# DLRM tower: ten tables by one-hot products instead of nine, two examples to a Gram product, and a last unit of 64 examples

### What is the reference?

```python
e = jnp.stack([tbl_f[ids[:, f]] for f in range(26)], axis=1)      # rows: 12500, 125000, 1000 or 1250
combined = jnp.concatenate([dense[:, None, :], e], axis=1)         # [512, 27, 128]
inter = jnp.einsum('bfd,bgd->bfg', combined, combined)             # 27x27 Gram matrix per example
z = jnp.concatenate([dense, inter[:, TRIU_I, TRIU_J]], axis=1)     # 351 pairs
h = jnp.concatenate([z, dense], axis=1)                            # 607
h = jnp.maximum(h @ W_top1 + b_top1, 0.0)                          # 512
h = jnp.maximum(h @ W_top2 + b_top2, 0.0)                          # 256
y = h @ W_top3                                                     # [512, 1]
```

### What was edited?

Table 10 moves from the gathered to the looked-up tables. The looked-up ones use three pairs of PSUM banks, and the last six are done two tables to a one-hot instruction of 1024 columns; ids of the looked-up tables are loaded as int16. `RAWS` and `SPLITS` grow from 3 and 2 to 5 and 4, and the weights and scratch tensors now lie in the raw table buffers. The first three tiles have 16 gathers each; for the last 128 examples four tables are concatenated to one source, and each gather takes 32 examples of four tables, so that the quarters of this tile come in order: 64 gathers in all. `rows` is a ring of five groups. POOL waits for steps of TensorE (`GATHER_AFTER`) and for the ring. A Gram product takes two examples (59 weight columns, 54 moving columns; the cross blocks are not used), and a Gram unit is 64 examples, so there are eight. The MLP runs in batches of 128, 128, 128, 64 and 64; products of 64 columns are issued in two halves of the output rows. The last unit is transposed, picked, turned and multiplied chunk by chunk.

```diff
-SMALL = [4, 6, 11, 13, 17, 20, 25, 7, 8]
+SMALL = [4, 7, 6, 11, 13, 17, 20, 25, 8, 10]
...
+QUADS = [GATHERED[i:i + 4] for i in range(0, len(GATHERED), 4)]
+QUARTER = B // (4 * TILES)
+LAST_TILE = TILES - 1
+GROUPS = [[(t, 4 * i + j) for j in range(4)] for t in range(LAST_TILE) for i in range(4)]
+GROUPS += [[(r, i) for i in range(4)] for r in range(3)] + [[(3, i) for i in range(3)], [(3, 3)]]
+GROUPS_BEFORE = [4 * t for t in range(TILES)] + [len(GROUPS)]
...
+HALF = B // (2 * TILES)
+UNITS = B // HALF
+BATCHES = [(0, P), (P, P), (2 * P, P), (3 * P, HALF), (3 * P + HALF, HALF)]
...
-    RAWS, SPLITS, HOTS, ACT_HOTS = 3, 2, 6, 3
-    HALVED = 2
-    WARM_UPS = 10
+    RAWS, SPLITS, HOTS, ACT_HOTS = 5, 4, 5, 2
+    LOOKS = [(k, k + 1) for k in range(4)] + [(k, k + 2) for k in range(4, K, 2)]
+    SINGLES = 4
+    FIRST_PARTS = [(0, 2), (2, 4), (4, 8)]
+    ROW_GROUPS = 5
+    HALVED = (1, 2, 3, 4, 5)
+    WARM_UPS = 13
     WEIGHT_LOADS = 6
+    ID_LOADS = [(0, 1), (1, 2), (2, 4), (4, 6), (6, 8), (8, K)]
...
+        ids_rep = sb("ids_rep", [P, K, B], i16)
...
-        feat = sb("feat", [D, B, NF])
+        feat = sb("feat", [D, B, SQ])
...
+        def look_banks(pair):
+            return [mlp_ps[:, :, :].rearrange("p a n -> p (a n)"), gram_b, gram_a][(LAST_PAIR - pair) % 3]
...
+        ACT_AT = [(7,), (3, 6, 9), (3, 7), (3, 7)]
+        ACT_AT += [tuple(range(chunks(k0) - (2 if chunks(k0) == MAX_CHUNKS else 1), chunks(k0))) for k0, k1 in LOOKS[SINGLES:]]
+        DVE_AT = [[c for c in range(chunks(k0)) if c not in ACT_AT[u]] for u, (k0, k1) in enumerate(LOOKS)]
+        HOTS_BEFORE = [sum(len(d) for d in DVE_AT[:u]) for u in range(N_LOOKS + 1)]
...
+        EARLY = [[], [], [], [0, 1], [2], [3], [4, 5]]
+        DENSE_AFTER = 5
...
+        STEPS = rows_until(7) + gram_pieces(0, 0, 1) + gram_pieces(1, 0, 1) + [("dense", 0)] + rows_until(8)
+        STEPS += [("pairs", 0)] + gram_pieces(2, 0, 1) + [("pairs", 1)] + gram_pieces(3, 0, 1) + [("dense", 1)]
+        STEPS += rows_until(9) + [("pairs", 2)] + hidden1_pieces(0, 0, 1) + rows_until(10)
+        STEPS += hidden1_pieces(0, 1, 2) + [("pairs", 3)] + hidden1_pieces(0, 2, 4) + hidden1_pieces(1, 0, 1)
+        STEPS += rows_until(11) + [("hidden2", 0)] + hidden1_pieces(1, 1, 3) + [("output", 0)] + rows_until(12)
+        STEPS += [("dense", 2)] + hidden1_pieces(1, 3, 4) + gram_pieces(4, 0, 1) + gram_pieces(5, 0, 1)
+        STEPS += rows_until(13) + [("hidden2", 1), ("pairs", 4), ("output", 1), ("pairs", 5)]
+        STEPS += hidden1_pieces(2, 0, 2) + rows_until(14) + hidden1_pieces(2, 2, 4) + gram_pieces(6, 0, 1)
+        STEPS += rows_until(15) + [("dense", 3), ("hidden2", 2), ("pairs", 6)] + gram_pieces(7, 0, 1)
+        STEPS += rows_until(16) + hidden1_pieces(3, 0, 2) + rows_until(17) + hidden1_pieces(3, 2, 4)
+        STEPS += gram_pieces(7, 1, 2)
+        STEPS += [("output", 2), ("hidden2", 3), ("last_dense", 4), ("wrap", 7), ("pairs", 7), ("output", 3), ("finish", 4)]
...
+        GATHER_AFTER = {37: ("gram", 0), 39: ("gram", 1), 41: ("gram", 2), 43: ("gram", 3), 44: ("pairs", 1),
+                        48: ("pairs", 3), 50: ("rows", 10), 52: ("hidden2", 0), 53: ("hidden1", 1), 55: ("gram", 4),
+                        57: ("gram", 5), 59: ("hidden2", 1), 60: ("pairs", 5), 61: ("rows", 13), 63: ("hidden1", 2)}
...
+            number = 0
+            for n, group in enumerate(GROUPS):
+                if n >= ROW_GROUPS:
+                    pool.wait_ge(turn_done, JOB["rows", n - ROW_GROUPS] + 1)
+                if n == GROUPS_BEFORE[LAST_TILE]:
+                    pool.wait_ge(quad_done, 1)
+                for slot, (a, i) in enumerate(group):
+                    if number in GATHER_AFTER:
+                        step, m = GATHER_AFTER[number]
+                        if step == "gram":
+                            pool.wait_ge(gram_done, m + 1)
+                        elif step == "hidden1":
+                            pool.wait_ge(h1_done, m + 1)
+                        elif step == "hidden2":
+                            pool.wait_ge(h2_done, m + 1)
+                        else:
+                            pool.wait_ge(turn_done, JOB[step, m] + 1)
+                    number += 1
+                    place = rows[:, n % ROW_GROUPS, slot, :]
+                    if n < GROUPS_BEFORE[LAST_TILE]:
+                        tab = GATHERED[i]
+                        nc.gpsimd.indirect_dma_start(
+                            place, None, tables[tab][:, :],
+                            bass.IndirectOffsetOnAxis(ap=idx[:, a, tab:tab + 1].bitcast(u32), axis=0),
+                        ).then_inc(rows_in[n], 16)
+                    else:
+                        nc.gpsimd.indirect_dma_start(
+                            place, None, quads[i][:, :],
+                            bass.IndirectOffsetOnAxis(ap=idx_quad[:, a, i:i + 1].bitcast(u32), axis=0),
+                        ).then_inc(rows_in[n], 16)
...
+            def product(k, c, part, columns):
+                first, last = part is hi and c == 0, part is lo and c == chunks(k) - 1
+                return nc.tensor.matmul(look_banks(k // 2)[:, k % 2 * B:(k % 2 + 1) * B],
+                                        part[:, k % SPLITS, c * D:(c + 1) * D], columns, start=first, stop=last)
...
+                starts = [w0 // D for w0, w1 in parts(k0)]
+                for c in range(chunks(k0)):
+                    if c in starts:
+                        pe.wait_ge(lo_done, SPLIT[k1 - 1, starts.index(c)])
+                    columns, used = one_hot(u, c)
+                    for k in range(k0, k1):
+                        product(k, c, hi, columns[:, (k - k0) * B:(k - k0 + 1) * B])
+                        done = product(k, c, lo, columns[:, (k - k0) * B:(k - k0 + 1) * B])
...
+            def gram(u, piece):
+                if u >= UNITS - 2:
+                    needed = [GROUPS_BEFORE[LAST_TILE] + 1, GROUPS_BEFORE[LAST_TILE] + 2, len(GROUPS) - 1]
+                    pe.wait_ge(turn_out, JOB["rows", needed[u - (UNITS - 2) + piece]] + 1)
+                elif u % 2 == 0 and piece == 0:
+                    pe.wait_ge(turn_out, JOB["rows", GROUPS_BEFORE[u // 2 + 1] - 1] + 1)
                 if piece == 0:
-
-                    pe.wait_ge(turn_out, JOB["rows", GROUPS_BEFORE[t + 1] - 1] + 1)
-                    pe.wait_ge(look_out, K if t == 0 else K + 1)
-                    if t == 0:
-                        pe.wait_ge(gram_cleared, 1)
-                    if t >= 2:
-                        pe.wait_ge(gram_out, t - 1)
-                for s in range(piece * SQ // GRAM_PIECES, (piece + 1) * SQ // GRAM_PIECES):
-                    for j in range(P // SQ):
-                        b = t * P + j * SQ + s
-                        last = nc.tensor.matmul(gram_ps[t % 2][j * SQ:j * SQ + NF, s * SQ:s * SQ + NF],
-                                                feat[:, b, :], feat[:, b, :], start=True, stop=True)
-                if piece == GRAM_PIECES - 1:
+                    if u == 0:
+                        pe.wait_ge(gaps_done, 1)
+                        pe.wait_ge(look_out, LOOK_COPIES - 1)
+                    if u == 1:
+                        pe.wait_ge(look_out, LOOK_COPIES)
+                    if u >= 2:
+                        pe.wait_ge(gram_out, u - 1)
+                found = gram_ps[u % 2][:, :].rearrange("p (s e g) -> p s e g", e=2, g=SQ)
+                half = SQ // 2
+                for s in range(piece * half // gram_parts(u), (piece + 1) * half // gram_parts(u)):
+                    for j in range(2):
+                        b = u * HALF + j * SQ + 2 * s
...
+                        two = feat[:, b:b + 2, :].rearrange("p e f -> p (e f)")[:, 0:SQ + NF]
+                        last = nc.tensor.matmul(found[2 * j * SQ:2 * j * SQ + SQ + NF, s, :, 0:NF], two, feat[:, b:b + 2, 0:NF],
+                                                start=True, stop=True)
...
+            def turn_chunk(u, c):
+                pe.wait_ge(picked, u + c + 1)
+                nc.tensor.transpose(last_places[c], pairs_s[:, u % 2, c * CHUNK:(c + 1) * CHUNK],
+                                    ident[:]).then_inc(last_turn, 1)
...
+            def product_of(o, weights, columns, start, stop):
+
+                if o.shape[-1] > HALF:
+                    return nc.tensor.matmul(o, weights, columns, start=start, stop=stop, skip_group_check=True)
+                for j in range(2):
+                    last = nc.tensor.matmul(o[j * HALF:(j + 1) * HALF, :], weights[:, j * HALF:(j + 1) * HALF], columns,
+                                            start=start, stop=stop, skip_group_check=True)
+                return last
...
+            def finish(q):
+                n = BATCHES[q][1]
+                turn_chunk(last_u, 1)
+                turn_chunk(last_u, 2)
+                pe.wait_ge(chunk_act, 1)
+                finish_chunk(q, 0)
+                pe.wait_ge(chunk_dve, 1)
```

(209 more changed lines are left out.)

502 lines of the change are left out of this document (273 added, 229 removed).

### What does the profiler show before the change?

One profiled execution on the slowest core, in us unless ns is written; L12 is line 12 of the kernel. 1 busy time (PEld: TensorE's weight loads), 2 busy tenths in 40 slices (PEclk: granted clock), 3 DMA queues, 4 the chain that ended last, 5 costly groups with the idle time before them and its releaser, 6 DMA issues.

```text
span 116.7 us, 3377 instructions
## 1 busy us (share of the span) xinstructions
PE 93.8 (80%) x1478; PEld 77.4 (66%) x1478; DVE 52.2 (45%) x97; ACT 53.2 (46%) x86; POOL 74.4 (64%) x73
## 2 busy tenths in 40 slices
PE   5769958949799590699993467999999989929992
PEld 2247736738588470578873356999888969919790
DVE  4386929195997967296500520018002610206021
ACT  4084859497979796484360001004800261302421
POOL 3777777687878887777777677677777771000000
PEclk9985999999999999859999755599999999999999
DMA  1789999997969899951122121121121121000000
GB/s 60 234 216 290 216 256 238 202 225 190 265 135 257 227 267 273 237 162 45 45 63 55 51 66 56 46 65 53 45 69 55 45 60 35 0 6 6 0 0 1
DMA packets 7416, 14.06 MB, mean 120 GB/s; under 512 B 2164, under 2 KB 3316, under 8 KB 7402
## 3 DMA queue, kind: packets, MB, share of 16 engines
q1 hardware_dynamic: 5226, 9.39, 31.6%
q0 software_dynamic: 2176, 4.46, 14.9%
HBM read 13.84 MB, written 0.00 MB: 119 GB/s over the span
## 4 chain that ended last, share of the span: by engine, by line
PE 48%; POOL 25%; issue 15%; DMA 8%; DVE 1%; ACT 1%; ACTq 0%
POOL rows L291 25%; PE gram_b L326 9%; PE mlp_ps L392 8%; DMA rows<-in_tbl,idx 7%; PE gram_a L362 6%; PE gram_b L362 5%; PE turn_ps L312 5%; PE mlp_ps L403 3%; PE mlp_ps L389 3%; PE turn_ps L374 2%; DMA idx<-in_ids 1%; PE gram_b L425 1%; PE mlp_ps L454 1%; PE gram_a L414 1%; PE mlp_ps L414 1%
## 5 line engine op out<-in xcount | busy, mean ns | idle before, releaser
L291 POOL DMA_INDIRECT rows<-in_tbl,idx x68 | 73.5, 1081 | 21.7 <-issue 20.4
L326 PE MATMUL gram_b<-hot,hi 125*128 125x512 f32 x65 | 27.3, 428 | 4.8 <-DVE hot L628 2.9
L628 DVE TENSOR_SCALAR hot<-ids_rep,rownum 125x512 fp32r<-125x512 int32 x65 | 27.5, 488 | 6.8 <-PE gram_b L326 4.1
L326 PE MATMUL gram_b<-hot,lo 125*128 125x512 f32 x65 | 27.0, 425 | 0.0
L499 ACT COPY feat<-turn_ps 128x512 f32<-128x512 f32 (+1 forms) x20 | 12.1, 644 | 20.7 <-PE turn_ps L312 20.7
L326 PEld LDWEIGHTS gram_b<-hot,hi 125*128 125x128 f32 x65 | 13.1, 202 | 8.8 <-issue 3.7
L615 DVE TENSOR_TENSOR lo<-raw,hi 125x1024 fp32r<-125x1024 f32 (+2 forms) x11 | 11.8, 1079 | 8.9 <-ACT hi L512 8.8
L326 PEld LDWEIGHTS gram_b<-hot,lo 125*128 125x128 f32 x65 | 13.6, 210 | 2.8
L512 ACT CAST hi<-raw 125x1024 fp32r<-125x1024 f32 (+2 forms) x11 | 10.2, 939 | 9.0 <-DMA raw<-in_tbl 9.0
L312 PE MATMUL turn_ps<-ident,rows 128*128 128x128 f32 x68 | 10.0, 277 | 5.0 <-DMA rows<-in_tbl,idx 5.0
L649 DVE TENSOR_SCALAR h<-mlp_ps 128x512 f32<-128x512 f32 x3 | 2.1, 692 | 25.4 <-PE mlp_ps L392 25.4
(11 more groups left out here) (59 smaller groups left out, 83.4 us busy)
## 6 DMA issues: line engine op xcount, KB each, us to landing
raw<-in_tbl SPq DMA_DIRECT2D x6, 448.0 KB
ids_rep<-in_ids_small SPq DMA_DIRECT2D x9, 256.0 KB, 7.1
raw<-in_tbl SPq DMA_DIRECT2D x2, 560.0 KB
rows<-in_tbl,idx POOLq DMA_INDIRECT x68, 6.3
wp<-in_w_pairs SPq DMA_DIRECT2D x1, 702.0 KB
wd<-in_w_dense SPq DMA_DIRECT2D x1, 512.0 KB
w_sb<-in_w SPq DMA_DIRECT2D x1, 512.0 KB
raw<-in_tbl SPq DMA_DIRECT2D x2, 224.0 KB, 3.9
```

What stands on the lines that cost most here:

```text
L291: nc.gpsimd.indirect_dma_start(rows[:, t, f, :], None, tables[tab][:, :], bass.IndirectOffsetOnAxis(ap=idx[:, t, tab:tab + 1].bitcast(u32) ...
L326: done = nc.tensor.matmul(look_ps[:, k % 2, :], part[:, k % SPLITS, c * D:(c + 1) * D], one_hot, start=first, stop=last)
L628: nc.vector.tensor_scalar(hot[:, n % HOTS, :], ids_rep[0:TP_ROWS, k % RAWS, :], rownum[0:TP_ROWS, col:col + 1], None, ALU.is_equal).then_i ...
```

### What were the times without the change?

| | us |
|---|---|
| median of 3 runs | 118.12 |
| profiled execution, its own time | 118.52 |
| its span | 116.7 |
| busy PE / PEld | 93.8 / 77.4 |
| busy POOL | 74.4 |
| busy ACT / DVE | 53.2 / 52.2 |
| chain that ended last: PE, POOL, issue, DMA | 48%, 25%, 15%, 8% |

### What was predicted before the run?

The prediction took POOL's row of gathers and the last tile's way to the output as the bound: last gather 91.5 us, 13 us to the last copy, 1.8 us outside the span, given as 106.5 us, range 102 to 113.

### What happened to the run time?

The kernel now needs 6.8% less time.

The kernel after took 109.22 us (median of 10 runs, 107.86 to 110.74), the one before in the same comparison 118.46 us; the ratio is 0.9325 (95% interval 0.9245 to 0.9404). The ratio compares only the faster executions of each kernel, so it is nearer to one than 109.22 / 118.46. The forecast was 106.5 us, within 102 to 113. The forecast gain was 11.6 us, the measured one 9.2 us.

The account below looks back on a forecast made before the run.

Parts of the forecast that it names:

- POOL's row of gathers: Gathers issued without break on POOL, said to set the end; four fewer take 5.5 us off the row.
- POOL's waits: Holds of POOL's gathers by the ring and TensorE's steps, put at 2 to 3 us in all.
- The look-ups: Table look-ups before the Gram products, forecast to end no later than before, at 54 to 57 us.
- The end of the row: Last gather on POOL: 28 gathers from about 54 us, plus holds, end near 91.5 us, 5 us earlier.
- last gather plus tail: Sum of the last gather's end and the time to the last copy: 91.5 + 13 = 104.5 us.
- the tail: From the last gather to the last output copy: 13 us instead of 18.5.
- What was forecast to shrink: Work behind the last gather: smaller last Gram part, pair work by chunks, 64-column matmuls; 5.5 us less.
- the last half unit: Gram products left at the end, half of one unit of 64 examples: about 1.2 us.
- The case that the forecast feared: Held gathers and TensorE's steps delay each other, DVE passes delay the end: 119 us or more; chance of slower 0.06.
- 1.8 us behind the last copy: Time outside the span, 1.8 us, added to the 104.5 us at which the last copy was to end.
- The Gram term: The last tile's 4.8 us of Gram products become half of one unit of 64, about 1.2 us.
- The added work of eight units: TensorE feeds 8 units instead of 4 through DVE's transposes; no time added, as DVE was nearly idle there.

### Why the forecast of the time held, and where its reasons did not

The main cause of the measured outcome is that TensorE's queue, busy or paused from the first to the last step, became shorter. POOL's row of gathers, which the forecast took for the bound, did not set the end of the changed kernel. Without POOL's waits for TensorE's steps its last gather started 2.7 us earlier, and the time was 109.15 us instead of 109.22. From the first Gram product to the end of the last copy it took 51.60, 51.60 and 51.61 us in three kernels whose last gathers started at 87.8, 90.4 and 92.1 us, the last with two gathers more. The row is not far behind as a bound: with four gathers more TensorE waited 2.6 us for rows, and the kernel took 114.06 us. The tightest group had 2.4 us to spare.

The span became 8.7 us shorter. The look-ups gave 5.2 us of it, as the first Gram product starts at 54.83 instead of 60.03. Behind them the Gram product of two examples gave 6.0 us: with that part alone undone, the stretch from there to the last copy took 57.60 us instead of 51.60, and the kernel 115.74 us instead of 109.22. That is 2.5 us more than the 55.12 us of the kernel before, so the other changes behind the look-ups (eight units, batches of 64 examples, the last unit by chunks) cost 2.5 us together; their single shares were not measured.

The mechanism of the Gram part is not fewer columns or cheaper products. Each product leaves two matmul records, each with a weight load. In pairs 64 examples are 64 records and take 1.87 us. One by one they are 128 records, and 127 of them took 1.85 us at full clock between two pauses. What counts is the number of instructions. In the timeline of the kernel before, the one-by-one products stop again and again, each time for nothing that the profile shows:

```profile
63.71 1.71 PE L362 MATMUL gram_a<-feat 128*27 128x27 f32 x116 [1.78 <-issue]
65.29 0.27 PE L362 MATMUL gram_b<-feat 128*27 128x27 f32 x11
66.97 1.91 PE L362 MATMUL gram_b<-feat 128*27 128x27 f32 x128 [1.42 <-issue]
70.70 0.49 PE L362 MATMUL gram_b<-feat 128*27 128x27 f32 x21 [1.82 <-issue]
...
105.03 0.66 PE L362 MATMUL gram_b<-feat 128*27 128x27 f32 x55 [2.27 <-issue]
```

Between pauses stand 116 + 11 = 127 and then 128 matmuls, each with its weight load, 254 and 256 instructions. From the pause that ends at 70.70 to the one that ends at 105.03 the timeline has 759 matmuls, six times 126.5. The Trainium skill (page "Runtime: NRT & Kernel Launch", section "Instruction fetch mechanics") says that an engine's instructions come in 16 KiB blocks of 256, fetched by its own DMA queue. The spacing agrees with that. So does the number of 16 KB packets that the instruction queue moved in a whole execution: 11 before, 9 after and 13 with the pairing undone, where TensorE had 2956, 2290 and 3314 matmuls and weight loads, or 11.5, 8.9 and 12.9 times 256. That page of the Trainium skill also calls the cost of crossing a block "mostly hidden"; here the measurement decides otherwise: 1.42 to 2.27 us a time, 7.3 us in all after 60 us. Other transfers are not needed for a pause. The last one, from 102.76 to 105.03 us, comes after the last gather, and the DMA queues moved one packet from 100.00 us to its start, of the instruction queue, and none that began inside it:

```profile
q8 instruction: 1, 0.02, 3.0%
```

```profile
DMA packets 0, 0.00 MB, mean 0 GB/s; under 512 B 0, under 2 KB 0, under 8 KB 0
```

The clock fell in the second of the pauses and was 0.50 from 66.9 to 74.0 us; behind the last pause it stayed at 1.00. In pairs there is no pause left, and the clock stays at 1.00. That fetching causes the pauses is read from their spacing, from the packets and from their return with the instructions; nothing here changed the fetching alone.

The gain in the look-ups has more than one source. Before, TensorE stood 11.2 us between 6 and 60 us: 5.0 for gathered rows, 2.9 and 1.9 for one-hots and high parts, 1.4 for the dense features. After, it stood 3.3 us and was busy 36.4 of the 38 us from 14 to 52. So the Gram products could start 5.2 us earlier with twenty more look-up products. Part of this may be an indirect effect of fewer gathers: with four left out of the kernel before, it took 114.89 us, the group that TensorE waits for was turned 4.2 us earlier, and the whole gain of 2.9 us of span arose in the look-ups, none at the end. The gathers beside the loads also ran faster in that execution, so the share is uncertain.

Point by point. The end of the row was forecast at 91.5 us and came at 91.38; 2 to 3 us were allowed for POOL's waits, and the two longest held it 2.0 and 1.2 us. The look-ups were forecast to end at 54 to 57 us; the first Gram product started at 54.83. Those numbers were right, but the step "last gather plus tail" joined them wrongly. Removing four gathers from the kernel before brought nothing behind the look-ups, so there, too, TensorE's queue set the pace from the first Gram product on. The failed term is the tail, put at 13 us from the last gather to the last copy: it measured 15.05. What was forecast to shrink did shrink: from the turning of the last rows to the last copy it took 15.74 us before and 9.60 after, 6.1 us less where 5.5 were forecast, and the last half unit took 0.86 us where 1.2 was forecast. But TensorE turned the last rows 5.45 us after the last gather had ended, where it had been 2.77 us before:

```profile
99.41 0.55 PE turn_ps L312 x5
```

These 2.7 us more are TensorE's own backlog, and the forecast had no term for it. When POOL no longer waited for TensorE, the same gap grew to 8.5 us and the time stayed. The case that the forecast feared, gathers and TensorE's steps holding each other up, did not come, as that run shows. A second term was missing: the forecast put 1.8 us behind the last copy, for what lies outside the span, but the span itself ends 1.6 us after the last copy. In both kernels 3.4 us lie between the last copy and the execution's own time (115.15 and 118.52 us before, 106.43 and 109.80 after). And 104.5 + 1.8 is 106.3, not 106.5. The profiled execution took 109.80 us, 3.5 us above 106.3: 2.05 for the tail and 1.6 for the missing term, less 0.1 for the row.

The Gram term was also read wrongly in its kind: the 4.8 us of the last tile included 2.27 us of pause and were put down as work that halves with the number of examples; the pauses of all the other tiles, and their half clock, were not in the sum at all. With those pauses still there the kernel took 115.74 us, outside the stated range of 102 to 113. The forecast did not know that the pairing would remove them, so that the time fell into the range is in part luck. The added work of eight units was taken as free; TensorE's busy time from the first Gram product on rose by 3.2 us.

What stays open: the share of each single look-up change (one-hots for two tables at once, deeper buffers, smaller id loads, fewer gathers) in the 5.2 us was not measured.

### What carries over to other kernels?

A chain that passes through one engine's queue without a wait is a bound of its own, even where another engine's row ends at nearly the same moment: test which one sets the end by moving one of them alone. Idle time called issue, at equal distances in the count of instructions, points to a stretch of tiny instructions that outruns their supply: make fewer and larger ones, as the pairing did here, or mix them with longer ones. When slack is estimated, take the tightest group and not the last, and count from a step that both kernels share. A wait can cost more than its length where the clock falls behind it. When a forecast is added up from times in the trace, follow them to the end of the execution and not only to the last instruction.

### What did the runs show of the hardware that was not expected?

- A stream of small matmuls (27 columns, about 15 ns from start to start) paused 1.4 to 2.3 us about every 128 matmuls with their weight loads; mixed with 128-column products, Gram products in the kernel before had no pause at 85 to 91 us, and with the pairing undone some of 0.8 to 1.0 us. Doing two examples at once (29 ns from start to start) removed all of the pauses.
- These small matmuls hardly feel the clock: 127 took 1.85 us at 1.00 and 128 took 1.91 us at 0.50. The 128-column products do: eight took 1.16 and 2.08 us.
- In one execution a wait of 2.6 us for rows cost 4.1 us: behind it the clock was 0.65 over 4.9 us, and sixteen products took 3.53 us instead of 2.08.
- A one-hot instruction of 1024 columns took 747 ns and one of 512 columns 482 ns, both from int16 ids; from int32 ids 512 columns had taken 488 ns, so the width brought the gain and not the type:

```profile
L870 DVE TENSOR_SCALAR hot<-ids_rep,rownum 125x1024 fp32r<-125x1024 int16 x22 | 15.1, 747 | 0.0
L870 DVE TENSOR_SCALAR hot<-ids_rep,rownum 125x512 fp32r<-125x512 int16 x26 | 11.2, 482 | 2.3 <-DMA ids_rep<-in_ids_small 2.3
```
